# Interleaving the rank rows of a group's four samples across the partitions

### What does this kernel compute?

```python
x = x + einsum('bct,bcd->bdt', x, w0[subjects])            # 32 samples x 32 rows x 256
def lora(x, W, A, B):                                      # per sample: A[idx], B[idx]
    return x @ W + (x @ A[idx]) @ B[idx]                   # rank R = 16, 8 adapters
h = silu(lora(x, Wg, Ag, Bg)) * lora(x, Wu, Au, Bu)        # 256 -> 1024
x = x + lora(h, Wd, Ad, Bd)                                # 1024 -> 256
```

### Which lines change?

The 128 partitions of B's rows (and the matching columns of `a_grp`, `xa`, `xd`) are ordered (hi/lo, rank, sample) instead of (sample, hi/lo, rank). Sample s's 32 rows now go to partitions s, s+4, s+8, ..., and no longer to 32s to 32s+31. The mask `own` grows from 8 to 128 columns, and the row constants test another bit of the partition number.

```diff
@@ -53,7 +53,7 @@
 
 
         idx_i = sb("idx_i", [1, S], I32)
-        own = sb("own", [P, 2 * SG])
+        own = sb("own", [P, 2, R, SG])
         act_warm = sb("act_warm", [P, 1])
         ident = sb("ident", [P, P])
         w0_rep = sb("w0_rep", [P, N, C])
@@ -65,8 +65,8 @@
         xs_hi = sb("xs_hi", [P, 2, 4, P], F32R)
         xs_lo = sb("xs_lo", [P, 2, 4, P], F32R)
         a_raw = sb("a_raw", [P, 2, N, K, R])
-        a_grp = sb("a_grp", [P, 2, K, 2, SG, R])
-        xa = sb("xa", [P, 2, 2, SG, 2, R])
+        a_grp = sb("a_grp", [P, 2, K, 2, R, SG])
+        xa = sb("xa", [P, 2, 2, 2, R, SG])
         w_raw = sb("w_raw", [P, NC, 2, K, CH])
         w_hi = sb("w_hi", [P, 2, K, I], F32R)
         w_lo = sb("w_lo", [P, 2, K, I], F32R)
@@ -86,7 +86,7 @@
         h = sb("h", [P, 2, CH])
         hT_hi = sb("hT_hi", [P, 2, T, P], F32R)
         hT_lo = sb("hT_lo", [P, 2, T, P], F32R)
-        xd = sb("xd", [P, SG, 2, R])
+        xd = sb("xd", [P, 2, R, SG])
         xd_hi = sb("xd_hi", [P, P], F32R)
         xd_lo = sb("xd_lo", [P, P], F32R)
         out_sb = sb("out_sb", [P, 2, D])
@@ -241,14 +241,14 @@
                     sp.wait_ge(b_ready, NC * (g - 2) + c + 1)
                 for s in range(SG):
                     rows = b_part(B_all[bass.ds(ns[s], 1), :, 0:2 * I].rearrange("a r i -> (a r) i"), c)
-                    sp.dma_start(b_part(b_raw[s * C:(s + 1) * C, g % 2], c), rows).then_inc(b_raw_in[g % 2][c], 16)
+                    sp.dma_start(b_part(b_raw[s:P:SG, g % 2], c), rows).then_inc(b_raw_in[g % 2][c], 16)
 
             def gather_bd(g, ns):
                 if g >= 2:
                     sp.wait_ge(bd_grp_ready, g - 1)
                 for s in range(SG):
                     rows = B_all[bass.ds(ns[s], 1), :, 2 * I:BW].rearrange("a r i -> (a r) i")
-                    sp.dma_start(bd_raw[s * C:(s + 1) * C, g % 2], rows).then_inc(bd_raw_in[g % 2], 16)
+                    sp.dma_start(bd_raw[s:P:SG, g % 2], rows).then_inc(bd_raw_in[g % 2], 16)
 
             def load_wd(c):
                 sp.dma_start(wd_raw[:, c].rearrange("p t d -> p (t d)"),
@@ -309,7 +309,7 @@
                     pool.wait_ge(a_done, g - 1)
                 for s in range(SG):
                     last = pool.tensor_copy(
-                        a_grp[:, g % 2, :, :, s, :],
+                        a_grp[:, g % 2, :, :, :, s],
                         a_raw[:, :, bass.ds(ns[s], 1), :, :].rearrange("p m a k r -> p k (m a) r"))
                 last.then_inc(a_grp_ready, 1)
 
@@ -612,7 +612,7 @@
                     pe.wait_ge(xd_lo_ready, g)
                 if g + 3 < G:
                     pe.wait_ge(xa_ready, g + 4)
-                pe.transpose(side_ps[:, 0:P], xd[:].rearrange("p s l r -> p (s l r)"), ident[:]).then_inc(xdT_done, 1)
+                pe.transpose(side_ps[:, 0:P], xd[:].rearrange("p l r s -> p (l r s)"), ident[:]).then_inc(xdT_done, 1)
 
             def rank_out(g):
                 pe.wait_ge(bd_grp_ready, g + 1)
@@ -709,13 +709,13 @@
             dve.memset(own[:], 0.0).then_inc(dve_step, 1)
             dve.wait_ge(dve_step, 1)
             for s in range(SG):
-                last = dve.memset(own[s * C:(s + 1) * C, s:2 * SG:SG], 1.0)
+                last = dve.memset(own[s * C:(s + 1) * C].rearrange("p m r s -> p (m r) s")[:, :, s], 1.0)
             last.then_inc(own_ready, 1)
             dve.wait_ge(row_ready, 1)
-            dve.tensor_scalar(row_bit[:], row[:], R, None, ALU.bitwise_and).then_inc(dve_step, 1)
+            dve.tensor_scalar(row_bit[:], row[:], LR, None, ALU.bitwise_and).then_inc(dve_step, 1)
             dve.wait_ge(dve_step, 2)
-            dve.tensor_scalar(is_lo[:], row_bit[:], 1.0 / R, None, ALU.mult).then_inc(consts_ready, 1)
-            dve.tensor_scalar(sign_lo[:], row_bit[:], -2.0 / R, 1.0, ALU.mult, ALU.add).then_inc(consts_ready, 1)
+            dve.tensor_scalar(is_lo[:], row_bit[:], 1.0 / LR, None, ALU.mult).then_inc(consts_ready, 1)
+            dve.tensor_scalar(sign_lo[:], row_bit[:], -2.0 / LR, 1.0, ALU.mult, ALU.add).then_inc(consts_ready, 1)
 
             def diagonal(g):
                 if g == 0:
@@ -727,7 +727,7 @@
                     skip_runtime_bounds_check_because="adapter indices are 0..N-1")
                 for s in range(SG):
                     last = dve.tensor_scalar(w0_diag[:, g, s], w0_rep[:, bass.ds(ns[s], 1), :].rearrange("p a c -> p (a c)"),
-                                             own[:, s:s + 1], None, ALU.mult)
+                                             own[:, 0, 0, s:s + 1], None, ALU.mult)
                 last.then_inc(diag_ready, 1)
 
             def x1_add(g):
@@ -740,10 +740,10 @@
                 if g >= 2:
                     dve.wait_ge(xaT_done, g - 1)
                 dve.tensor_tensor(
-                    xa[:, g % 2].rearrange("p m s l r -> p (m s) l r"),
-                    a_at(g).rearrange("p (j r) -> p j r", r=R).unsqueeze(2)
-                    .to_broadcast([P, 2 * SG, 2, R]),
-                    own[:].unsqueeze(2).unsqueeze(3).to_broadcast([P, 2 * SG, 2, R]), ALU.mult).then_inc(xa_ready, 1)
+                    xa[:, g % 2].rearrange("p m l r s -> p m l (r s)"),
+                    a_at(g).rearrange("p (m j) -> p m j", m=2).unsqueeze(2).to_broadcast([P, 2, 2, LR]),
+                    own[:].rearrange("p m r s -> p m (r s)").unsqueeze(2).to_broadcast([P, 2, 2, LR]),
+                    ALU.mult).then_inc(xa_ready, 1)
 
             def weight_lo(i):
                 raw, hi, lo, _ = splits[i]
@@ -799,9 +799,8 @@
                 if g >= 1:
                     dve.wait_ge(xdT_done, g)
                 dve.tensor_tensor(
-                    xd[:], y_ps[g % 2][:, rank_cols(g)].rearrange("p (s r) -> p s r", s=SG).unsqueeze(2)
-                    .to_broadcast([P, SG, 2, R]),
-                    own[:, 0:SG].unsqueeze(2).unsqueeze(3).to_broadcast([P, SG, 2, R]), ALU.mult).then_inc(xd_ready, 1)
+                    xd[:], y_ps[g % 2][:, rank_cols(g)].rearrange("p (s r) -> p r s", s=SG).unsqueeze(1)
+                    .to_broadcast([P, 2, R, SG]), own[:], ALU.mult).then_inc(xd_ready, 1)
 
             def rank_lo(g):
                 dve.wait_ge(xd_hi_ready, g + 1)
```

### What did one profiled run look like?

The page is one execution under the profiler, slowest core; times in us unless marked ns, Lnnn a source line. Parts: engine busy times, 40 slices in busy tenths (PEclk is TensorE's granted clock), DMA queues, the critical chain, the costliest instruction groups (busy, mean ns, idle before and its releaser), DMA issues.

```text
span 124.6 us, 2299 instructions
## 1 busy us (share of the span) xinstructions
PE 117.0 (94%) x646; PEld 101.9 (82%) x646; DVE 79.4 (64%) x162; ACT 60.3 (48%) x106; POOL 22.3 (18%) x71
## 2 busy tenths in 40 slices
PE   6999399969999999999999999999999999999991
PEld 6847287769888898989898888989898989898890
DVE  2475797996869596777368663949274838432531
ACT  4065758766971836454281709181554354304200
POOL 2322006992540017000502000030000000000000
PEclk9999999999999999999999999999999999999999
DMA  3999999999318549485312524072000001000101
GB/s 55 366 282 297 305 313 276 263 262 241 88 42 236 139 123 238 116 239 140 112 56 60 154 71 141 3 191 61 5 30 12 0 0 42 0 5 0 42 0 42
DMA packets 10717, 15.74 MB, mean 126 GB/s; under 512 B 1874, under 2 KB 5074, under 8 KB 10706
## 3 DMA queue, kind: packets, MB, share of 16 engines
q1 hardware_dynamic: 10418, 15.21, 45.2%
q10 hardware_dynamic: 288, 0.39, 1.0%
HBM read 14.55 MB, written 1.05 MB: 125 GB/s over the span
## 4 chain that ended last, share of the span: by engine, by line
PE 76%; SPq 9%; DMA 8%; issue 2%; ACT 1%; DVE 1%
DMA b_raw<-in_B_all 8%; PE y_ps L589 7%; PE y_ps L592 7%; PE y_ps L590 7%; PE hT_ps L570 5%; PE up_ps L519 5%; PE gate_ps L515 5%; PE gate_ps L519 5%; PE gate_ps L527 5%; PE up_ps L527 5%; PE up_ps L515 5%; SPq L244 4%; PE gate_ps L536 3%; PE gate_ps L535 3%; PE up_ps L535 3%; PE up_ps L536 3%
## 5 line engine op out<-in xcount | busy, mean ns | idle before, releaser
L397 ACT ACTIVATE sg<-gate_ps 128x512 f32<-128x512 f32 x16 | 9.5, 595 | 41.2 <-PE gate_ps L536 41.2
L756 DVE SCALAR_TENSOR_TENSOR b_grp<-b_raw,is_lo,b_grp 128x1024 fp32r<-128x1024 f32 x16 | 20.5, 1279 | 2.8 <-ACT b_grp L377 2.8
L784 DVE TENSOR_TENSOR hT_lo<-hT_ps,hT_hi 128x512 fp32r<-128x512 f32 (+1 forms) x16 | 10.7, 671 | 17.5 <-ACT hT_hi L404 17.5
L377 ACT ACTIVATE b_grp<-b_raw,sign_lo 128x1024 fp32r<-128x1024 f32 x16 | 18.5, 1155 | 3.1 <-DMA b_raw<-in_B_all 3.1
L589 PE MATMUL y_ps<-wdx,hT_hi 128*128 128x320 f32 x60 | 19.4, 323 | 0.0
L322 POOL COPY ad_grp<-ad_raw 128x128 f32 x32 | 13.5, 463 | 28.4 <-DVE wdx L761 18.6
L592 PE MATMUL y_ps<-wdx,hT_lo 128*128 128x320 f32 x60 | 18.6, 310 | 0.0
L590 PE MATMUL y_ps<-wdx,hT_hi 128*128 128x320 f32 x60 | 18.5, 309 | 0.0
L792 DVE TENSOR_TENSOR h<-up_ps,sg 128x512 f32<-128x512 f32 x16 | 11.1, 691 | 9.8 <-issue 8.0
L311 POOL COPY a_grp<-a_raw 128x64 f32 x32 | 8.3, 303 | 30.9 <-PE side_ps L497 24.8
L515 PE MATMUL up_ps<-w_hi,xs_hi 128*128 128x512 f32 x32 | 11.6, 444 | 0.0
(11 more groups left out here) (103 smaller groups left out, 207.9 us busy)
## 6 DMA issues: line engine op xcount, KB each, us to landing
b_raw<-in_B_all SPq DMA_DIRECT2D x64, 128.0 KB, 2.8
x_sb<-in_x SPq DMA_DIRECT2D x4, 256.0 KB, 8.0
w_raw<-in_Wg SPq DMA_DIRECT2D x2, 512.0 KB, 6.3
w_raw<-in_Wu SPq DMA_DIRECT2D x2, 512.0 KB, 8.1
wd_raw<-in_Wd SPq DMA_DIRECT2D x2, 512.0 KB, 11.1
bd_raw<-in_B_all SPq DMA_DIRECT2D x32, 32.0 KB, 2.0
out_dram<-out_sb SPq DMA_DIRECT2D x8, 128.0 KB, 1.8
ad_raw<-in_A_down SPq DMA_DIRECT2D x1, 512.0 KB, 9.8
```

The source lines that it names most:

```text
L377: act.activation(b_part(b_grp[:, g % 2], c), b_part(b_raw[:, g % 2], c), ACT.Copy, scale=sign_lo[:]).then_inc(b_hi_ready, 1)
L756: dve.scalar_tensor_tensor(out=rows, in0=b_part(b_raw[:, g % 2], c), scalar=is_lo[:], in1=rows.bitcast(F32), op0=ALU.mult, op1=ALU.add).th ...
L784: dve.tensor_tensor(hT_lo[:, q % 2, ts], hT_at(q, ts), hT_hi[:, q % 2, ts].bitcast(F32), ALU.subtract).then_inc(hT_lo_ready, 1)
```

### How long did it take before?

| | |
|---|---|
| median of 3 runs | 128.68 us (125.2 to 130.69) |
| the profiled execution | 126.51 us |
| its span in the trace | 124.6 us |
| TensorE matmul busy | 117.0 us (94%) |
| TensorE weight loads busy | 101.9 us (82%) |
| VectorE / ScalarE / GpSimd busy | 79.4 / 60.3 / 22.3 us |
| moved by DMA | 15.74 MB, mean 126 GB/s |
| `b_raw` gathers | 64 of 128 KB, median 2.8 us from issue to landing |
| `bd_raw` gathers | 32 of 32 KB, median 2.0 us |

### Faster or slower?

Slower: a run takes 1.3% more time than it did.

The changed kernel took 127.43 us (median of 20 runs, 126.38 to 128.97) against 127.21 us for the kernel before (20 runs, 124.63 to 130.76). The ratio is 1.0129, 95% interval 1.0087 to 1.0171: slower by about 1.3%. The ratio compares the runs within 1.5% of each kernel's fastest, 15 of the changed kernel (mean 127.17 us) and 6 of the kernel before (mean 125.55 us), whose times spread more, while the medians of all 20 runs differ by only 0.2%. The profiled execution took 127.40 us with a span of 125.5 us. The one profiled before took 126.51 us with a span of 124.6 us, so the two profiles show only part of the difference.

What follows compares the result with a forecast made beforehand. TensorE was taken to set the end from about 30 us on, with two earlier waits for data through ScalarE; losing about 0.9 and 1.0 us of them gives about 2 us, or 1.6%: 126.6 us, range 123.8 to 128.9.

Steps and rivals of the forecast that it cites:

- the transfers get faster: DMA loads of B chunks: 0.5 MB lands in 2.4 us, where 366 GB/s would need 1.4.
- the first wait: TensorE's 2.1 us ahead of the first rank matmul, through ScalarE's 1.36 us for the first chunk; loses about 0.9 us.
- the 0.8 us estimated: Time saved for each B chunk of 0.5 MB, so that the third, at 24.53, lands over 2 us sooner.
- The wait at line 482: TensorE's second wait for data, 1.0 us, through ScalarE's 0.82 us for the third chunk; loses its 1.0 us.
- The 366 GB/s: Transfer rate while only x and the weights are under way; 241 to 313 once gathers are among them.
- What it moves is where the gathers write: Gathers of B's rows: only their destination partitions change; bytes, packets and instruction counts stay as they are.
- other engines take no longer: Engines beside the two waits: no added time, VectorE's and GpSimd's new strides being on the same element counts.
- the sum stopped at 25 us: Sum of the two waits' losses, 0.9 and 1.0 us: about 2 us, or 1.6%; third chunk at 24.53.
- fed from about 30 us on: TensorE sets the end from there: no idle time until the tail, and nothing in the change shortens its work.
- The way to a slower kernel that was named: Scattered partitions make transfers less efficient: 1.2 us more for each of three chunks, 132.3 us; chance of slower 0.06.
- the engines' new strides: VectorE's and GpSimd's work on the reordered partitions: same element counts, so no longer than before.

### Why was the prediction wrong?

The forecast was 126.6 us, about 2 us or 1.6% faster, because a sample's rows of B, spread over every fourth partition, would land sooner. The kernel became 1.3% slower (ratio 1.0129, interval 1.0087 to 1.0171; by the medians of all 20 runs 0.2%). That 127.43 us lies inside the range given, 123.8 to 128.9, is luck: the range was wide, and the forecast started from 128.68 us, a median of three runs that became 127.21 over 20.

**The main cause.** A gather with a partition step of four takes SyncE about twice as long to issue: 602 ns instead of 317 for each of the 64 `b_raw` gathers, 491 instead of 321 for each of the 32 `bd_raw` gathers. SyncE issues nearly all loads one after another, so the second half of Wg is issued at 7.67 us instead of 6.36 and the gathers of group 2 begin at 29.37 us instead of 21.61. What the faster transfers give in the first 28 us is spent on waits for what SyncE issues late: in the changed kernel's profile 1.6 us of TensorE for Wg, and 0.7 us when group 2's first chunk comes at 34.44 us. Of the two only the second is steady: in two other profiles with strided gathers Wg came at 13.38 and 13.67 us, and TensorE did not wait for it. The kernel before with only this issue time added (a 0.30 us register load ahead of each `b_raw` gather and every second `bd_raw` gather) took 1.0115 times as long (1.0064 to 1.0165), though its profile does not show in which wait. The changed kernel with x's second quarter and the second halves of Wg and Wu issued by ScalarE instead came back to 1.0005 (0.9955 to 1.0055); there the loads also start sooner. A lower clock is not the cause: the ten runs of the changed kernel with a mean granted clock of 0.996 or more took 126.98 us on average, still 1.1% over the 125.55 us of the kernel before.

**Right: the transfers get faster, and the first wait goes.** The same 10,418 packets took 39.1% of the DMA engines' time instead of 45.2%. The first chunk was there by 10.04 us instead of 11.93, more than the 0.8 us estimated, and the 2.1 us wait ahead of the first rank matmul vanished. The wait at line 482, forecast to lose its 1.0 us, kept 0.7 us, now for VectorE. The 366 GB/s from which the estimate came were read as a rate without gathers, but they belong to 3.1 to 6.2 us, when SyncE already issued gathers (from 3.94 us on), so the 0.8 us had a weak ground. The third chunk was there by 23.16 us instead of 24.53; with only the gathers' destinations changed, by 21.70. That run had ScalarE 2.2 us ahead of the kernel before at 28.30 us, close to the 2 us forecast, and lost 1.89 us of TensorE's time ahead of 36.8 us, because group 2's first chunk came at 33.60 us. The Trainium skill, page "SBUF — State Buffer", section "Door 1: The DMA port swizzle", says that 32 neighbouring partitions reach 8 of 16 DMA ports, and by its table every fourth partition reaches all 16. The share that fell from 45.2 to 39.1% agrees in direction; no run here shows the ports themselves.

**Wrong: "What it moves is where the gathers write".** This step left out the engine that issues them. The prediction counted bytes, packets and instructions, all unchanged, and let "other engines take no longer" stand for VectorE and GpSimd; SyncE's issue was not in the sum, and the profile's busy table does not count it. At 0.285 and 0.17 us more for each gather it is 5.9 us by the first gather of group 2, three times the forecast gain. SyncE had slack before (12.6 and 9.0 us of waits for free buffers of `b_raw` and `bd_raw`), but later in the span, none in its first 25 us.

**Wrong: the sum stopped at 25 us.** It took TensorE as fed from about 30 us on, whatever came. In the changed kernel it waits once more, for group 2, because the queue that had been ahead of it by then no longer is. With group 2's first gathers issued ahead of other loads that wait went, but ScalarE then stood 4.09 us at group 2's `bd_raw` (its rows of B for the down projection), and the kernel reached 1.0031 (0.9994 to 1.0069). At this chunk later issue and faster transfer nearly cancel: with the new layout but gathers in blocks it was issued from 21.64 us on and came at 33.26 us, with only the destinations changed it was issued from 28.59 us on and came at 33.60 us.

**The way to a slower kernel that was named, less efficient transfers, is not what happened.** They became more efficient; their issue became dearer.

**Wrong, but off the path: the engines' new strides.** GpSimd's `a_grp` copies slowed from 232 to 298 ns, against the forecast that they would not; with the new layout alone and gathers in blocks the span was 124.3 us (124.6 before), so this did not show in the time. VectorE's `xa` and `xd` work kept its times (415 and 283 ns before, 414 and 282 after).

**What stays open.** Why Wg's second half came at 15.49 us in the changed kernel's profile, but at 13.38 us with only the destinations changed and at 13.67 us with group 2's gathers moved ahead, when all three issued it at 7.7 us, was not tested. The size of the loss is less sure than its interval says: the kernel before, built once more with an edit that left no trace in its instructions, took 126.04 to 126.98 us in four runs, while the six of its runs that the ratio uses took 124.63 to 126.17 us. Nor was it tested what the change would bring if the strided gathers were as quick to issue as the others.

### What carries over to other kernels?

A change of a DMA's access pattern has two prices, the transfer and its issue, and only the first shows in bytes and packets: read the issue duration on the queue of the engine that starts it, multiply by the number of issues ahead of each load that is waited for, and compare with the slack of that stage. A queue that has slack over the whole span can have none in the first stage, where it also carries the weights. If rows are to be spread over the partitions, relieve the queue with it: here moving three loads to an idle engine's queue gave back about 1.2%. The Trainium skill, page "DMA: Bandwidth & Descriptors", section "Rules for kernel authors", says that spreading DMAs over issuing engines only saves issue time; the runs agree in direction, since with blocks, whose issue is cheap, the same move gained nothing and cost 2.1% (1.0211).

### What did the runs show of the hardware?

- The issue time of a DMA to 32 partitions depended on the partition step: 317 ns in a block and 602 ns with a step of four, for 32 rows of two pieces (128 KB); 321 and 491 ns for 32 rows of one piece (32 KB).
- The granted clock fell to a mean of 0.66 between 15 and 20 us in two profiles with blocks, that with added issue time and that with the weights issued by ScalarE, after TensorE had waited 1.8 and 2.0 us: from 16 to 18 us it was 0.50, that is 1.2 GHz. After a wait of 2.3 us in the strided kernel with the same edit it stayed at 1.00, as it did in the kernel before after 2.1 us. The 2.1% with blocks do not come from this: two runs at a mean clock of 0.999 or more took 128.28 and 128.83 us, beside 127.76 us for the profiled one at 0.986.
- A strided write by GpSimd (pieces of 16 elements put down with a step of four) took 298 ns for 128x64 elements, 232 ns without the step.
